# Another order of routing steps in the first expert groups, and the f16 halves of the Gelu outputs made by quarters

## What was changed

In the first three expert groups and the dense stage, routing steps of GpSimd, ScalarE, VectorE and TensorE stand in another order. In all 64 units the high half is copied in four quarters of 448 columns, each one Gelu behind, and the low half is subtracted in four quarters; the semaphores `hhi_done` and `hlo_done` count quarters. The sizes of the units and the arithmetic are the same.

```diff
--- before.py
+++ after.py
@@ -592,15 +592,15 @@
             scale(LN_OUTER, 1)
             scale(LN_THREE, 2)
             first_routing(1)
+            scale(LN_OUTER, 2)
             gaps(0)
             scale(LN_THREE, 3)
             weigh_experts(0, 0)
-            scale(LN_OUTER, 2)
+            first_routing(2)
+            gaps(1)
             scale(LN_OUTER, 3)
-            first_routing(2)
+            weigh_experts(1, 1)
             first_routing(3)
-            gaps(1)
-            weigh_experts(1, 1)
 
             def pieces(l, k0, k1):
 
@@ -617,7 +617,7 @@
                     cuts = (3, 4, 6) if g == 2 else (6, 7, 8)
                 else:
                     cuts = 2 * g, 2 * g + 1, 2 * g + 2
-                first = l == 0 and g < 3
+                first = l == 0 and g == 2
                 if r is not None and not first:
                     gaps(r[0])
                 if f is not None:
@@ -819,10 +819,10 @@
             dense_hidden(2, 0)
             second_norm(CHUNKS - 1)
             dense_hidden(2, 1)
-            outer_norm(0)
             dense_hidden(2, 2)
             second_gained(CHUNKS - 1, LAST_BANK)
             dense_hidden(2, 3)
+            outer_norm(0)
             dense_hidden(3, 0)
             third_norm(1)
             for q in range(1, FT):
@@ -841,16 +841,23 @@
                     act.wait_ge(b1_done, l + 1)
                 if not first_use:
 
-                    act.wait_ge(hlo_done, u - 1)
+                    act.wait_ge(hlo_done, u * FT - FT)
+
+                def half(q):
+
+                    act.wait_ge(gelu_done, u * FT + (q + 1))
+                    nc.scalar.copy(h_hi[par][:, q, :], h32[par][:, q, :]).then_inc(hhi_done, 1)
+
                 for q in range(FT):
                     k = e * FT + q
                     act.wait_ge(hid_mm, u * FT + (q + 1))
                     nc.scalar.activation(h32[par][:, q, :], bank[q][:, 0:CW], ACT.Gelu, scale=1.0 / WS,
                                          bias=b1_fold[l % 2][:, k:k + 1]).then_inc(gelu_done, 1)
-                act.wait_ge(gelu_done, u * FT + FT)
-                if not first_use:
-                    act.wait_ge(y_mm, u - 1)
-                nc.scalar.copy(h_hi[par], h32[par]).then_inc(hhi_done, 1)
+                    if q == 1 and not first_use:
+                        act.wait_ge(y_mm, u - 1)
+                    if q:
+                        half(q - 1)
+                half(FT - 1)
 
             def group(l, g):
                 f = follower(l, g)
@@ -862,24 +869,24 @@
                         if e == 1:
                             gate(0)
                             split_xt(1, 1)
+                            outer_norm(2)
                             third_norm(CHUNKS - 1)
-                        if e == 2:
-                            outer_norm(2)
-                        if e == 3:
-                            outer_norm(CHUNKS - 1)
                     if second:
                         if e == 0:
                             gate(1)
                             split_xt(2, 2)
-                        if e == 2:
-                            split_xt(CHUNKS - 1, CHUNKS - 1)
+                            outer_norm(CHUNKS - 1)
                         if e == 3:
                             gate(2)
-                    if l == 0 and g == 2 and e == 3:
-                        gate(3)
+                            split_xt(CHUNKS - 1, CHUNKS - 1)
+                    if l == 0 and g == 2:
+                        if e == 1:
+                            split_xt(CHUNKS, 0)
+                        if e == 3:
+                            gate(3)
                     if e == 1 and r is not None and not (l == 0 and g < 3):
                         gate(r[0])
-                    if e == 3 and f is not None and not start:
+                    if e == 3 and f is not None and not start and not second:
                         split_xt(f[0], f[2])
 
             for l in range(LAYERS):
@@ -1167,12 +1174,12 @@
             outer_residual(0)
             third_variances(1)
             routing_statistics(0)
+            outer_residual(1)
             dense_residual(2)
-            outer_residual(1)
             third_variances(2)
             split_xt(0, 0)
+            dense_residual(3)
             routing_statistics(1)
-            dense_residual(3)
             compare_experts(0)
             rank_experts(0)
             third_variances(3)
@@ -1180,8 +1187,9 @@
 
             def low_parts(l, g, e):
                 u, par = units_before(l, g, e), e % 2
-                dve.wait_ge(hhi_done, u + 1)
-                V.tensor_tensor(h_lo[par], h32[par], h_hi[par], sub).then_inc(hlo_done, 1)
+                for q in range(FT):
+                    dve.wait_ge(hhi_done, u * FT + (q + 1))
+                    V.tensor_tensor(h_lo[par][:, q, :], h32[par][:, q, :], h_hi[par][:, q, :], sub).then_inc(hlo_done, 1)
 
             def accumulate(l, g, e):
 
@@ -1218,6 +1226,7 @@
                 for e in range(EXPERTS):
                     if g == 0 and 0 < l < LAYERS - 1 and e == 3:
                         fold_b1(l + 1, 6, TP * CT)
+                    third = l == 0 and g == 2
                     if start and e == 0:
                         copy_b1(1, 7)
                     if start and e == 2:
@@ -1226,17 +1235,23 @@
                     if second and e == 2:
                         compare_experts(2)
                         rank_experts(2)
-                    if second and e == 3:
-                        split_xt(CHUNKS - 1, CHUNKS - 1)
-                    if l == 0 and g == 2 and e == 1:
+                    if third and e == 1:
                         compare_experts(CHUNKS - 1)
                         rank_experts(CHUNKS - 1)
+                    if third and e == 3:
+                        compare_experts(CHUNKS)
                     low_parts(l, g, e)
                     if start and e == 1:
                         split_xt(1, 1)
                         fold_b1(1, 7)
+                    if second and e == 0:
+                        routing_statistics(CHUNKS - 1)
                     if second and e == 1:
                         split_xt(2, 2)
+                    if third and e == 0:
+                        split_xt(CHUNKS - 1, CHUNKS - 1)
+                    if third and e == 2:
+                        split_xt(CHUNKS, 0)
                     if e:
                         accumulate(l, g, e - 1)
                     elif not start:
@@ -1246,22 +1261,19 @@
                             finish(g - 1)
                         elif not second:
                             e_statistics(f[0], lambda i: y_grp[0:TP, i, :])
-                        if p is not None:
+                        if p is not None and not third:
                             split_xt(p[0], p[2])
-                    if second and e == 1:
+                    if second and e == 2:
                         e_statistics(f[0], lambda i: y_grp[0:TP, i, :])
                     if g == 0 and 0 < l < LAYERS - 1 and e == 1:
                         copy_b1(l + 1, 6)
-                    if start:
-                        if e == 1:
-                            outer_residual(CHUNKS - 1)
-                        if e == 2:
-                            routing_statistics(2)
-                        if e == 3:
-                            routing_statistics(CHUNKS - 1)
+                    if start and e == 1:
+                        routing_statistics(2)
+                    if start and e == 2:
+                        outer_residual(CHUNKS - 1)
                     if l == 0 and g >= 2 and e == 3:
                         output_bias(g)
-                    if e == 2 and p is not None:
+                    if e == 2 and p is not None and not third:
                         compare_experts(p[0])
                     if e == 3 and p is not None:
                         rank_experts(p[0])
@@ -1696,7 +1708,7 @@
                 u, s, par = units_before(l, g, e), l % 2, e % 2
                 if is_int(g, 0):
                     pe.wait_ge(w_split, 2 * EXPERTS * l + (EXPERTS + e + 1))
-                pe.wait_ge(hlo_done, u + 1)
+                pe.wait_ge(hlo_done, u * FT + FT)
                 if not (is_int(u) and u < 2):
                     pe.wait_ge(acc_done, u - 1)
                 for i in range(CT):
@@ -1720,14 +1732,18 @@
                         transposes_e(1, 1)
                     if second and e == 2:
                         logits(2, 0, 2)
-                    if l == 0 and is_int(g, 2) and e == 1:
+                    third = l == 0 and is_int(g, 2)
+                    if third and e == 1:
                         logits(CHUNKS - 1, 0, CHUNKS - 1)
+                        transposes_e(CHUNKS, 0)
+                    if third and e == 3:
+                        logits(*p)
                     if is_int(g, 0) and l < LAYERS - 1 and e == (3 if l else 2):
 
```

(8 more changed lines are left out.)

## What the kernel has to compute

```python
def _moe_layer(x, rw, rb, g, b, w1, b1, w2, b2):
    logits = jnp.einsum('bsh,he->bse', x, rw) + rb
    probs = jax.nn.softmax(logits, axis=-1)
    vals, idx = jax.lax.top_k(probs, K)
    vals = vals / vals.sum(axis=-1, keepdims=True)
    mu = x.mean(axis=-1, keepdims=True)
    xc = x - mu
    xhat = xc * jax.lax.rsqrt((xc * xc).mean(axis=-1, keepdims=True) + EPS)
    xe = xhat[None] * g[:, None, None, :] + b[:, None, None, :]
    h = jax.nn.gelu(jnp.einsum('ebsh,ehf->ebsf', xe, w1) + b1[:, None, None, :], approximate=False)
    y = jnp.einsum('ebsf,efh->ebsh', h, w2) + b2[:, None, None, :]
    expert_out = x[None] + y
    comb = jnp.einsum('bsk,bske->bse', vals, jax.nn.one_hot(idx, E, dtype=x.dtype))
    return jnp.einsum('bse,ebsh->bsh', comb, expert_out)
...
x = x + jnp.tanh(g_xattn[0]) * _L0_xattn_ref(_layernorm(x, axis=-1), ctx_1024, ...)
x = x + jnp.tanh(g_ffn[0]) * _L0_ffn_ref(_layernorm(x, axis=-1), ...)
```

## The kernel as it stood

| | before |
|---|---|
| median of 3 runs | 909.45 us (908.18 to 911.12) |
| the profiled execution's own time | 910.44 us |
| its span in the trace | 908.7 us |
| mean granted clock | 0.984 |
| TensorE busy | 853.5 us (94%) |
| VectorE / ScalarE / GpSimd busy | 621.7 / 585.0 / 595.5 us |

### Profiler output for the unedited kernel

How to read it: one execution, slowest core, us unless ns; L and a number is a source line. 1 busy time by engine, 2 the same in 40 slices (tenths; PEclk the granted TensorE clock), 3 DMA queues, 4 the chain that set the end, 5 groups by cost and what they waited for, 6 DMA issues and landing times.

```text
span 908.7 us, 36376 instructions
## 1 busy us (share of the span) xinstructions
PE 853.5 (94%) x16188; PEld 631.2 (69%) x16188; DVE 621.7 (68%) x1191; ACT 585.0 (64%) x792; POOL 595.5 (66%) x878
## 2 busy tenths in 40 slices
PE   4899999999999999999999794999899999999997
PEld 3567777777776777777765363777678767877876
DVE  6656666666666766666665583687878887887765
ACT  3756666566665666666656493775577757777774
POOL 6656675575675665666685566899868886886110
PEclk9999999999999999999999898999999999999999
DMA  8112212212212112212011000010101010000000
GB/s 296 35 37 71 71 38 71 72 37 72 71 38 71 60 49 72 71 38 72 4 49 48 1 3 1 1 48 1 48 1 48 1 47 3 1 0 2 12 11 21
DMA packets 10355, 38.41 MB, mean 42 GB/s; under 512 B 1112, under 2 KB 4824, under 8 KB 9184
## 3 DMA queue, kind: packets, MB, share of 16 engines
q1 hardware_dynamic: 9776, 35.39, 11.7%
q10 hardware_dynamic: 432, 0.81, 0.3%
HBM read 35.28 MB, written 0.92 MB: 40 GB/s over the span
## 4 chain that ended last, share of the span: by engine, by line
PE 73%; DVE 16%; ACT 5%; issue 3%; POOL 2%; DMA 1%; SPq 0%; DVEq 0%; ACTq 0%; POOLq 0%
PE psum L1279 62%; PE psum L1386 7%; DVE part_max L944 4%; DVE q_region L1184 3%; PE psum L1363 3%; ACT q_region L848 3%; ACT q_region L853 2%; DVE y_tm L1204 1%; DMA x_tm<-in_x 1%; DVE stats L905 1%; DVE neg L951 1%; DVE neg_max L949 1%; DVE larger L1141 0%; PE psum L1634 0%; PE psum L1301 0%
## 5 line engine op out<-in xcount | busy, mean ns | idle before, releaser
L944 DVE TENSOR_REDUCE part_max<-psum 112x2 f32<-112x1000 f32 x192 | 230.4, 1200 | 131.9 <-PE psum L1279 131.9
L848 ACT ACTIVATE q_region<-psum,b_fold 128x448 f32<-128x448 f32 x256 | 145.9, 633 | 77.8 <-PE psum L1279 76.5
L422 POOL TENSOR_TENSOR q_region<-q_region,ones 128x500 f16<-128x500 f32 x96 | 97.9, 1020 | 145.5 <-ACT q_region L666 145.5
L1184 DVE TENSOR_TENSOR q_region<-q_region 128x1792 f16<-128x1792 f32 x64 | 135.0, 2110 | 84.2 <-ACT q_region L853 84.0
L733 ACT ACTIVATE q_region<-psum 125x1792 f32<-125x1792 f32 x96 | 159.6, 1663 | 46.9 <-PE psum L1279 46.9
L1279 PE MATMUL psum<-q_region 128*112 128x128 f16 (+2 forms) x1920 | 168.5, 246 | 0.0
L1279 PEld LDWEIGHTS psum<-q_region 128*112 128x112 f16 (+1 forms) x1920 | 128.3, 124 | 31.3 <-issue 0.8
L853 ACT CAST q_region<-q_region 128x1792 f16<-128x1792 f32 x64 | 107.9, 1686 | 2.0
L1279 PEld LDWEIGHTS psum<-q,q_region 32*125 32x125 f32 x3072 | 105.1, 184 | 0.2
L1279 PE MATMUL psum<-q,q_region 32*125 32x112 f32 x3072 | 104.5, 268 | 0.0
L1386 PE MATMUL psum<-q_region 125*32 125x56 f32 x6144 | 102.6, 215 | 0.0
(11 more groups left out here) (185 smaller groups left out, 1652.7 us busy)
## 6 DMA issues: line engine op xcount, KB each, us to landing
t<-in_ctx_t SPq DMA_DIRECT2D x32, 750.0 KB, 4.4
w_raw<-in_w SPq DMA_DIRECT2D x8, 1024.0 KB, 5.1
x_tm<-in_x SPq DMA_DIRECT2D x4, 224.0 KB, 6.7
out<-x_tm SPq DMA_DIRECT2D x4, 224.0 KB, 2.5
squares_s<-in_squares ACTq DMA_DIRECT2D x1, 576.0 KB, 4.8
dense_s<-in_dense SPq DMA_DIRECT2D x1, 512.0 KB, 11.2
rows_s<-in_rows ACTq DMA_DIRECT2D x1, 201.0 KB, 7.3
b_raw<-in_b SPq DMA_DIRECT2D x8, 2.0 KB
```

Of the source, the lines that this page charges most:

```text
L422: T(k16[par][:, keys], k32[par][:, keys], ones32[:, 0:1].to_broadcast([P, KW]), mul).then_inc(k16_done, 1)
L848: nc.scalar.activation(h32[par][:, q, :], bank[q][:, 0:CW], ACT.Gelu, scale=1.0 / WS, bias=b1_fold[l % 2][:, k:k + 1]).then_inc(gelu_done, 1)
L944: V.tensor_reduce(out=part_max[0:PAIR, st:st + 2, r], in_=psum[0:PAIR, 5:7, 0:KW], axis=AX.X, op=ALU.max).then_inc(max_read, 1)
L1184: V.tensor_tensor(h_lo[par], h32[par], h_hi[par], sub).then_inc(hlo_done, 1)
```

## Expected

TensorE was taken as the limit, about 4.96 us a unit, with only its waits to win. Gains of 9, 2, 2, 5 and 2.3 us sum to 20.3, less 2 for new waits: 18.3 us, so 891 us, range 883 to 902.

## On the chip

New time over old: 0.983, so faster.

The changed kernel takes 894.76 us (median; 892.69 to 896.43) where the kernel before took 908.97 us: a ratio of 0.983, 95% interval 0.9801 to 0.9858, some 14 us. The profiled execution took 892.69 us, with a span of 890.9 us.

The account below looks back on a forecast made before the run.

Parts of the forecast that it names:

- new waits: In the crowded second and third expert groups: 2 us taken off the summed gain for new waits.
- The main cause: Second expert group, fourth token group's transposes: reordering GpSimd's gap and normalisations wins back 9 us of the 11.0 us wait.
- 2 us of clock: Same stretch, granted clock 0.74, partly at 1.2 GHz: a fuller TensorE gives back about 2 us more.
- The dense stage: Before the experts: the outer normalisation leaves the path of the 3.2 us wait, worth 2 us.
- The quarters: All expert units: shorter way from last Gelu to last low part saves some 5 of 7.1 us waits, 2.3 us tail.
- The tail: After the last Gelu: two quarter copies and one quarter subtraction replace whole ones of 1.69 and 2.11 us, saving about 2.3 us.
- The way to the other side: Expert units: ScalarE takes 5.2 us against TensorE's 4.96, 56 units lose 13 us, kernel 914 us; slower given 0.06.

## Looking back

### Why the prediction was right

The forecast was 891 us, from 883 to 902, and faster; it was 894.76. The direction and the main mechanism held. The largest single cause is the wait of 11.0 us that went; the lead grew by 14.9 us there, and 7.9 us of it were lost soon after. Measured apart, the two parts of the change weigh about the same: with the new order alone the kernel took 901.22 us (0.9897, 0.9868 to 0.9926), 8.4 us less than before, and with the quarters alone 900.19 us (0.9898, 0.9869 to 0.9927), 9.5 us less. The forecast gave them 11 and 7.3 us, together 18.3 us where 14.2 us were measured. In the order the gain was larger than forecast and the new waits were far too cheap; that the errors cancelled in part is luck. Below, the lead of a unit is how much earlier its first Gelu starts than in the kernel before, each in one trace.

- **The main cause: 11.0 us of TensorE's waiting in the second expert group.** The prediction traced it through ScalarE's gate to GpSimd, which normalised the fourth token group before it made the gap of the second. That was right: with the gap alone moved forward the kernel took 903.97 us (0.992, 0.9893 to 0.9946) and the wait fell to 5.9 us, while with the quarters alone it stayed at 9.7 us. With the whole new order and no quarters the lead over the kernel before grew by 14.0 us across that group, more than the 11 us forecast (9 us of the wait and 2 us of clock); with both parts it grew by 14.9 us. In the stretch from 560 to 580 us, into which that wait had reached, the mean granted clock went from 0.74 to 1.00, so matmuls that had run in part at the lower level, 1.2 GHz, ran at 2.4 GHz.
- **New waits: 2 us taken off, 7.9 us lost.** This step was mis-sized. GpSimd, which works in the order written, reached the normalisation for the next layer's second group behind two pieces of weight splitting, 10 us after its statistics were ready. TensorE waited 4.7 us for it, the clock of that stretch fell to 0.83, and the lead fell from 15.9 to 8.0 us. With only the pieces moved behind it, the lead there was still 15.1 us and the kernel took 890.70 us (0.9781, 0.9757 to 0.9806). With the order alone the lead fell from 13.7 to 6.0 us there: more than half of what the order had won was lost at the next late step.
- **The dense stage: 2 us forecast, nothing kept.** The forecast was that the outer normalisation leaves the path of a 3.2 us wait. That wait went, and one of 1.8 us behind it nearly so, but 3.6 us of waiting for the first group's normalisation took their place in the same stage. From the first dense matmul to the first Gelu of the experts it was 47.0 to 48.5 us in four traces with the old order of that stage and 44.4 to 46.4 us in four with the new one, so some 2 us did come. TensorE's first expert unit started 2.7 us earlier, and the third one 1.0 us later: what TensorE had won, VectorE, which came to its first subtraction only 1.3 us earlier, had not in full. VectorE came to the first low parts 2 us after their copies were made, still busy with statistics of the dense stage, and TensorE waited 2.3 us for them where it had waited 0.8 us. VectorE then ran eight quarter subtractions in a row from 525.8 to 530.1 us; beside them a GpSimd step of 0.20 us took 3.76 us, and the first group's gap, for which ScalarE's gate sat idle 3.9 us, came behind it. With that gap moved in front of the held step, a step of the gap itself was held for 4.30 us instead, and the third unit began no earlier. With whole halves in the new order the same lead was lost (3.3 us), so the quarters are not the cause. How much is due to the hold, and how much to the normalisation of 1.65 us that ScalarE now runs before the third unit, no run separates.
- **The quarters: 5 us of waits and 2.3 us of tail forecast, 9.5 us measured.** In the trace with the quarters alone 8.5 us are won up to the last unit and 1.4 us in the tail. The waits for low parts fell only from 7.1 to 4.7 us, but two waits of 1.5 us for VectorE's bias fold, not counted in the forecast, went as well, and the long wait lost 1.3 us.
- **The tail: 2.3 us forecast, 1.4 us measured.** The failed step is that the copies were counted as if they left the last Gelu in its place. The chains of waits of the kernel before and of the changed one end so (start, us, what):

```profile
894.47 2.29 ACT q_region L848 x4
...
896.78 1.70 ACT q_region L853
...
898.57 2.04 DVE q_region L1184
```

```profile
878.08 0.68 ACT q_region L854 x2
...
879.13 0.56 ACT q_region L849
879.69 0.54 ACT q_region L854
880.23 0.45 ACT q_region L849
880.68 0.54 ACT q_region L854
881.22 0.46 ACT q_region L849
...
881.71 1.17 DVE q_region L1192 x2
```

Gelus and copies take turns on one engine: from the first Gelu to the end of the last copy it is 3.60 us, and before it was 2.29 us of Gelus and 1.70 us of copy, so that this part gave only 0.4 us. The subtraction behind it went from 2.04 to 1.17 us.
- **The way to the other side: ScalarE busier than TensorE.** The forecast's slower case was that four Gelus and four quarter copies would take ScalarE over 5 us a unit. It did not come about. It was priced at the mean duration of a Gelu, 633 ns, for both; the means are 640 and 575 ns now, and neighbours overlap: the lines above step by 0.54 and 0.45 us, about 4 us for a unit. TensorE's unit, forecast at 4.96 us, takes 5.17 us, by the steps between first Gelus where nothing waits: 12 of the 258 matmuls by which it was worked out are router logits.

The two parts alone sum to 8.4 + 9.5 = 17.9 us, the change has 14.2 us. The product of the two ratios is 0.980, just below the measured interval of 0.9801 to 0.9858, but it has an uncertainty of its own, of some 0.004 by the two intervals; a loss between the parts is not shown.

### What to carry to other kernels

A long wait in an in-order kernel is a queue: when it goes, follow each engine to the next step that is late, and price that before the gain is booked. Look above all at what stands in the queue in front of a step whose inputs are long ready, as the weight pieces stood here. Cutting a chain of two engines into quarters pays by what the second engine no longer waits: in the tail 0.9 us came from the subtraction behind and 0.4 us from the copies.

### What the runs showed of the hardware

- **GpSimd stands still beside VectorE's subtractions, and for a whole run of them.** The step held in the changed kernel took 3.76 us, from 526.43 to 530.19 us, where the same line takes 0.20 us elsewhere, and VectorE's eight subtractions ran from 525.77 to 530.12 us:

```profile
525.77 4.35 DVE L1192 TENSOR_TENSOR q_region<-q_region 128x448 f16<-128x448 f32 x8
...
526.43 3.76 POOL L403 TENSOR_TENSOR ln_shift<-ln_neg,ln_scale 112x4 f32<-112x4 f32 x1
```

  The Trainium skill, "SBUF — State Buffer", section "Who interferes with whom", says that a VectorE instruction with two SBUF inputs contends with a GpSimd instruction that reads SBUF, and that the lock on the ports that the two engines share is exclusive. The traces agree, and show the step held not for one instruction (0.54 us from start to start) but until the run of eight had ended. In the kernel before, with whole halves, such steps were held for one subtraction: a gap step of 0.20 us took 1.93 us. With whole halves and the new order one was held for two in a row, 3.35 us. And a break lets go: at 538.5 us in the changed kernel 0.03 us lay between the second and the third of four subtractions, and a step that had begun with the first ended there, after 1.25 us.
- **Cutting one 1,792-column operation into four is cheap.** The copy went from 1.69 us to four that step by about 0.45 us in the chain, and two subtractions of 2.04 us became eight in 4.35 us, 0.54 us each; the mean durations, 575 and 693 ns, hide this, since neighbours overlap. Over all 64 units VectorE's whole busy time rose by 20.3 us, 0.3 us a unit, and ScalarE's by 5.3 us.
